# A four-group transformer layer on one core: engine programs reordered, and the router computed by tokens

### Which function is being tuned?

```python
x = x + attn(einsum('bct,bcd->bdt', x, w[subjects]), wq, wk, wv, wo)  # 32 heads of 16, rotary, causal
base   = einsum('btd,od->bto', x, W)
logits = einsum('btd,ed->bte', x, Wr) + one_hot(language) * 5.0       # 8 experts
gates  = softmax over the two largest logits, 0 elsewhere
h      = einsum('btd,erd->bter', x, A)
t      = base + 2.0 * einsum('bter,bte,eor->bto', h, gates, B)
t      = t[..., perm] in 16 blocks of 32 -> @ up (32x128) -> gelu -> @ down (128x32)
x = x + t[..., inverse of perm]
```

### What was edited?

The router's matmuls are cut by sequence slot: strip `b` holds the logits of the tokens of slot `b`, summed over the features in PSUM, and VectorE's transpose turns 32x32 blocks as it reads them. The turning product on TensorE and its PSUM bank go; the last group's banks are renumbered (`WOi`, `UNi`, not shown). The programs of the engines are reordered at the start, in the groups and at the end. In the diff, blank lines and the renumbering are left out.

```diff
             load_w("wk")
-            load_w("wv")
             sp.wait_ge(d_seq, 16)
             sp.dma_start(rows, seq_rows).then_inc(d_rows, 16)
-            load_x(1)
+            sp.wait_ge(d_w["wk"], 16)
+            load_w("wv")
             sp.wait_ge(d_rows, 16)
             sp.dma_start(wg[:, GT:TILES, :],
                          rows.rearrange("(t b) (c d) -> (b c) t d", b=BT, c=T)[:, GT:TILES, :]).then_inc(d_wgs, 16)
+            load_x(1)
...
             def router(g):
...
+                by_seq = xt[:, g % 2, :, :].rearrange("p c (t b n) -> p c t b n", t=GT, b=BT)
                 for k in range(KC):
-                    last = pe.matmul(bank(it)[T * k:T * k + T, 0:N], rT[:, k, :], xt[:, g % 2, k, :],
-                                     start=True, stop=True, skip_group_check=True)
+                    for b in range(BT):
+                        last = pe.matmul(bank(it)[T * b:T * b + T, 0:GT * T], rT[:, k, :], by_seq[:, k, :, b, :],
+                                         start=k == 0, stop=k == KC - 1, skip_group_check=True)
...
-            def turn_logits(g):
-                it = Fi(g, "LT")
-                wait_free(pe, it)
-                wait_read(pe, Fi(g, "LR"))
-                for t in range(GT):
-                    last = pe.matmul(bank(it)[:, E * t:E * t + E], lg[:, P * t:P * t + P], con("pick"),
-                                     start=True, stop=True)
-                last.then_inc(s_full(it), 1)
...
-            idle_products(16)
+            low, high = (0, 1), (2, 3)
+            idle_products(10)
             cond(0, 0)
             cond(0, 1)
-            idle_products(6)
...
             prep_b()
-            wait_w(pe, "wv")
             v(0, 0)
-            scores(0, 0)
             prep_w2(KC - 1)
             v(0, 1)
+            scores(0, 0)
             cond(1, 0)
             cond(1, 1)
             scores(0, 1)
             for g in range(G):
-                more = g + 1 < G
-                if g:
-                    router(g - 1)
+                if 0 < g < G - 1:
                     lora_down(g - 1, 0)
                     lora_down(g - 1, 1)
-                    if more:
-                        experts_base(g - 1, 0)
-                        turn_logits(g - 1)
-                    else:
-                        turn_logits(g - 1)
-                        experts_base(g - 1, 0)
-                    experts_base(g - 1, 1)
-                    experts_base(g - 1, 2)
-                    if not more:
-                        turn_gates(g - 1)
-                    experts_base(g - 1, 3)
-                if more:
+                    for c in range(KC):
+                        experts_base(g - 1, c)
                     qk(g + 1, "wq", Q, 0)
-                    if g:
-                        turn_gates(g - 1)
+                    turn_gates(g - 1)
                     qk(g + 1, "wq", Q, 1)
-                else:
+                    experts_lora(g - 1, 0)
+                    experts_lora(g - 1, 1)
+                    qk(g + 1, "wk", K_, 0)
+                    qk(g + 1, "wk", K_, 1)
+                    ffn_up(g - 1, 0)
                     for c in range(KC):
                         pv(g, 0, c)
-                if g:
-                    experts_lora(g - 1, 0)
-                    experts_lora(g - 1, 1)
-                if g == 0:
-                    pv(0, 0, 0)
-                    pv(0, 0, 1)
-                    qk(1, "wk", K_, 0)
-                    pv(0, 0, 2)
-                    pv(0, 0, 3)
-                    qk(1, "wk", K_, 1)
-                    v(1, 0)
-                    pv(0, 1, 0)
-                    pv(0, 1, 1)
-                    v(1, 1)
-                    pv(0, 1, 2)
-                    pv(0, 1, 3)
-                    wait_w(pe, "wo")
-                elif more:
-                    qk(g + 1, "wk", K_, 0)
-                    ffn_up(g - 1, 0)
-                    pv(g, 0, 0)
-                    pv(g, 0, 1)
-                    qk(g + 1, "wk", K_, 1)
                     ffn_up(g - 1, 1)
-                    pv(g, 0, 2)
-                    pv(g, 0, 3)
                     v(g + 1, 0)
+                    v(g + 1, 1)
                     ffn_down(g - 1, 0)
                     ffn_down(g - 1, 1)
-                    v(g + 1, 1)
                     for c in range(KC):
                         pv(g, 1, c)
                     ffn_down(g - 1, 2)
                     ffn_down(g - 1, 3)
+                elif g == 0:
+                    qk(1, "wq", Q, 0)
+                    qk(1, "wq", Q, 1)
+                    qk(1, "wk", K_, 0)
+                    for c in range(KC):
+                        pv(0, 0, c)
+                    qk(1, "wk", K_, 1)
+                    v(1, 0)
+                    v(1, 1)
+                    for c in range(KC):
+                        pv(0, 1, c)
+                    wait_w(pe, "wo")
                 else:
+                    lora_down(g - 1, 0)
+                    lora_down(g - 1, 1)
+                    for c in range(KC):
+                        experts_base(g - 1, c)
+                    turn_gates(g - 1)
+                    for c in range(KC):
+                        pv(g, 0, c)
+                    experts_lora(g - 1, 0)
+                    experts_lora(g - 1, 1)
                     ffn_up(g - 1, 0)
+                    for c in range(KC):
+                        pv(g, 1, c)
                     ffn_up(g - 1, 1)
-                    pv(g, 1, 0)
-                    pv(g, 1, 1)
-                    ffn_down(g - 1, 0)
-                    ffn_down(g - 1, 1)
-                    pv(g, 1, 2)
-                    pv(g, 1, 3)
-                    ffn_down(g - 1, 2)
-                    ffn_down(g - 1, 3)
...
                 wo_proj(g, 0)
                 wo_proj(g, 1)
-                if more:
-                    scores(g + 1, 1)
-                if g == 0:
-                    wait_read(pe, prep("w2", KC - 1))
-                    wait_read(pe, prep("b"))
-                    wait_w(pe, "a", 1)
-                    pe.wait_ge(d_w["r"], 16)
-                    pe.wait_ge(d_up, 16)
-                    pe.wait_ge(d_dn, 16)
-            low, high = (0, 1), (2, 3)
+                if g + 1 < G:
+                    scores(g + 1, 1, low)
+                    if g == 0:
+                        wait_read(pe, prep("w2", KC - 1))
+                        wait_read(pe, prep("b"))
+                        wait_w(pe, "a", 1)
+                        pe.wait_ge(d_w["r"], 16)
+                        pe.wait_ge(d_up, 16)
+                        pe.wait_ge(d_dn, 16)
+                    router(g)
+                    scores(g + 1, 1, high)
+            ffn_down(G - 2, 0)
+            ffn_down(G - 2, 1)
+            router(G - 1)
+            ffn_down(G - 2, 2)
+            ffn_down(G - 2, 3)
             lora_down(G - 1, 0)
-            router(G - 1)
-            experts_base(G - 1, 0, low)
-            experts_base(G - 1, 1, low)
-            turn_logits(G - 1)
             lora_down(G - 1, 1)
-            experts_base(G - 1, 0, high)
-            experts_base(G - 1, 1, high)
+            experts_base(G - 1, 0)
             turn_gates(G - 1)
+            experts_base(G - 1, 1)
+            experts_lora(G - 1, 0)
             experts_base(G - 1, 2)
-            experts_lora(G - 1, 0)
+            ffn_up(G - 1, 0)
             experts_base(G - 1, 3)
-            ffn_up(G - 1, 0)
             experts_lora(G - 1, 1)
-            ffn_up(G - 1, 1)
             ffn_down(G - 1, 0)
             ffn_down(G - 1, 1)
-            ffn_down(G - 1, 2)
-            ffn_down(G - 1, 3)
+            ffn_up(G - 1, 1)
...
             for i in range(2):
                 unpermute(0, 1, i)
                 unpermute(1, 1, i)
+            ffn_down(G - 1, 2)
+            ffn_down(G - 1, 3)
...
+            def exp_table():
+
+                sc.activation(unused[:, G - 1:G], con("pos"), ACT.Exp)
...
                 elif more:
                     h_out(g - 1)
+                    gate_exp(g - 1)
                     exp(g, 2)
-                    gate_exp(g - 1)
                     exp(g, 3)
                     gelu_table(g - 1)
                     probs_block(g, 0, 0)
+                    probs_block(g, 0, 1)
                     x2_out(g - 1, 0)
                     x2_out(g - 1, 1)
                     gelu(g - 1, 0)
-                    probs_block(g, 0, 1)
+                    probs_block(g, 1, 0)
+                    o_out(g, 0)
                     gelu(g - 1, 1)
-                    probs_block(g, 1, 0)
                     v_out(g + 1, 0)
-                    o_out(g, 0)
-                    y_out(g - 1, 0)
                     probs_block(g, 1, 1)
                     v_out(g + 1, 1)
+                    y_out(g - 1, 0)
                     o_out(g, 1)
                     y_out(g - 1, 1)
                 else:
...
                     x2_out(g - 1, 0)
                     x2_out(g - 1, 1)
```

(104 more changed lines are left out.)

### What did one profiled run look like?

The page is one execution under the profiler, slowest core; times in us unless marked ns, Lnnn a source line. Parts: engine busy times, 40 slices in busy tenths (PEclk is TensorE's granted clock), DMA queues, the critical chain, the costliest instruction groups (busy, mean ns, idle before and its releaser), DMA issues.

```text
span 219.0 us, 5965 instructions
## 1 busy us (share of the span) xinstructions
PE 201.7 (92%) x2536; PEld 175.5 (80%) x2536; DVE 148.0 (68%) x283; ACT 114.0 (52%) x188; POOL 123.2 (56%) x96
## 2 busy tenths in 40 slices
PE   4999698699999999999999999999999999896883
PEld 4989665598879899988679899886698966886753
DVE  3378799898588977874818797656598991255322
ACT  2174082692272527359953444399847776216460
POOL 6638996959795201687984003969979071640000
PEclk9999999999999999999999999999999999999999
DMA  6699952200001050000044320000245000260002
GB/s 198 220 352 309 364 207 99 80 20 3 0 3 52 3 191 0 4 0 4 0 49 52 113 82 0 3 3 0 24 50 123 6 0 3 28 71 0 0 3 96
DMA packets 10858, 15.43 MB, mean 70 GB/s; under 512 B 2288, under 2 KB 6544, under 8 KB 10832
## 3 DMA queue, kind: packets, MB, share of 16 engines
q1 hardware_dynamic: 8384, 11.99, 16.3%
q0 software_dynamic: 2160, 3.05, 8.3%
q10 hardware_dynamic: 288, 0.01, 0.1%
HBM read 11.25 MB, written 3.80 MB: 69 GB/s over the span
## 4 chain that ended last, share of the span: by engine, by line
PE 77%; DVE 7%; DMA 5%; issue 4%; ACT 3%; POOL 3%; POOLq 0%; DVEq 0%
PE ps_A L586 10%; PE ps_F L586 9%; PE ps_A L588 9%; PE ps_A L587 9%; PE ps_F L587 8%; PE ps_F L588 8%; PE ps_S L692 6%; PE ps_F L782 5%; DMA act<-in_L_attn_wk 3%; PE ps_A L618 3%; PE ps_S L670 2%; PE ps_S L797 2%; PE ps_F L810 2%; PE ps_A L692 2%; DVE wvT L1208 2%
## 5 line engine op out<-in xcount | busy, mean ns | idle before, releaser
L970 ACT ACTIVATE pbd<-pr 32x512 f32<-32x512 f32 x56 | 35.3, 630 | 5.9 <-DVE pr L1302 5.2
L528 POOL TENSOR_TENSOR pr<-pr,small 128x512 f32<-128x512 f32 x16 | 17.5, 1110 | 35.4 <-DVE small L1296 35.4
L467 POOL TENSOR_TENSOR rot<-rot,cst 128x512 f32<-128x512 f32 x14 | 19.1, 1361 | 14.9 <-DVE rot L1252 14.8
L508 POOL DMA_INDIRECT out<-y,row_at x12 | 19.4, 1620 | 8.7 <-ACT y L970 6.0
L1054 ACT ACTIVATE act<-ps_F 128x512 f32<-128x512 f32 x32 | 16.5, 603 | 11.7 <-PE ps_F L782 11.7
L1274 DVE TENSOR_TENSOR kbd<-kr,cst 128x512 f32<-128x512 f32 x16 | 20.6, 1316 | 2.4 <-POOL kr L471 2.4
L482 POOL TENSOR_TENSOR kbd<-kr,cst 128x512 f32<-128x512 f32 x16 | 20.1, 1282 | 2.1 <-PE ps_F L595 2.0
L586 PE MATMUL ps_A<-xc,wqT 128*128 128x256 f32 x64 | 18.2, 285 | 1.7 <-DVE xc L1220 1.7
L586 PE MATMUL ps_F<-xc,woT 128*128 128x256 f32 x64 | 18.3, 286 | 0.7 <-DVE xc L1201 0.7
L1014 ACT ACTIVATE pr<-pr 128x512 f32<-128x512 f32 x16 | 10.0, 631 | 16.4 <-DVE pr L1288 16.3
L586 PE MATMUL ps_A<-xc,wkT 128*128 128x256 f32 x64 | 18.3, 286 | 0.0
(11 more groups left out here) (176 smaller groups left out, 602.8 us busy)
## 6 DMA issues: line engine op xcount, KB each, us to landing
xs<-in_x SPq DMA_DIRECT2D x4, 512.0 KB, 6.1
xt<-in_xT SPq DMA_DIRECT2D x4, 512.0 KB, 3.6
out<-xt SPq DMA_DIRECT2D x3, 512.0 KB, 3.0
pbd<-in_L_attn_wq SPq DMA_DIRECT2D x2, 512.0 KB, 4.3
act<-in_L_attn_wk SPq DMA_DIRECT2D x1, 1024.0 KB, 6.0
act<-in_L_attn_wv SPq DMA_DIRECT2D x1, 1024.0 KB, 8.9
act<-in_L_attn_wo SPq DMA_DIRECT2D x1, 1024.0 KB, 8.6
out<-xt SPq DMA_DIRECT2D x2, 256.0 KB, 2.2
```

The lines of the kernel that those rows point to most:

```text
L467: pool.tensor_tensor(rv, rv, con("sin").unsqueeze(1).to_broadcast([P, 2 * N // T, T]), ALU.mult).then_inc(rot_sin, 1)
L508: pool.indirect_dma_start(out=out, out_offset=bass.IndirectOffsetOnAxis(ap=row_at[:, g, c:c + 1], axis=0), in_=y[:, c, :], in_offset=None, ...
L528: pool.tensor_tensor(pr[:, i, :, :], pr[:, i, :, :], mx[:, i, :].unsqueeze(2).to_broadcast([P, NH // 2, T]), ALU.mult).then_inc(normed, 1)
L970: return sc.activation(dst, src, ACT.Copy)
```

### How fast was the old version?

| | |
|---|---|
| median of 3 runs | 220.28 us (220.14 to 223.4) |
| the profiled execution, its own time | 220.77 us |
| its span in the trace | 219.0 us |
| TensorE busy (matmul) | 201.7 us, 92% |
| VectorE busy | 148.0 us, 68% |
| GpSimd busy | 123.2 us, 56% |
| ScalarE busy | 114.0 us, 52% |
| share of TensorE in the chain that ended last | 77% |
| granted TensorE clock | 9 of 9 tenths shown in every slice |

### What was predicted before the run?

TensorE was taken to bound the kernel, busy 46.98 of 47 us from 68 to 115 us. The sum was 220.3 - 0.5 (router) - 4.5 (end) - 2.0 (start) = 213.3 us, range 210.0 to 217.0.

### Faster or slower?

The kernel now needs 1.2% more time.

The changed kernel took 224.42 us (median of 10 runs, 223.99 to 225.91), and the kernel before, run beside it, 223.04 us (220.14 to 224.0): a ratio of 1.0125, 95% interval 1.0076 to 1.0175. It is slower by about 1.2%, where 213.3 us had been forecast. The kernel before itself varies with the granted clock of TensorE: it took 220.23 us in an execution at 1.000 and 222.75 us in one at 0.985, so the 220.28 us that the forecast started from is near its time at the full clock. Ratios leave out executions more than 1.5% above the fastest of their kernel; medians and ranges hold all of them.

What follows compares the result with a forecast made beforehand.

Steps and rivals of the forecast that it cites:

- The router stays at its price, and the turning product goes, -0.5 us: Router and turning products, four groups: router between 0.64 and 0.9 us, turning products' 0.35 us per group gone; net about -0.5 us.
- The new end gains 4.5 us: End: 1.9 us gate wait, 0.7 before the projection, 0.4 smaller waits, about 1.5 from unpermutation during the last gelus.
- the wait ahead of the last output projection: End: the last output projection's 0.67 us wait goes, as the products ahead of it move; counted as 0.7 us.
- The start gains 2 us: Start: earlier first blocks and a value-weight load off the key weights' queues recover about TensorE's 1.9 us w2b gather wait.
- A new order wins nothing in the full stretch: From 68 to 115 us, TensorE busy 46.98 of 47 us: a new order alone wins nothing, only removed products do.
- the strongest way to lose: Full stretch: ScalarE's new order delays TensorE some 2 us in each of two middle groups, start gains nothing; about 219 us.

### Why was the prediction wrong?

The main cause of the outcome: the new order of the start and of the two middle groups made TensorE wait for ScalarE and VectorE, and this cost more than the router and the new end won. With the old start put back alone, the kernel took 220.70 us instead of 224.42, and with the old middle on top of that 216.80 us.

Each of these kernels was run beside the kernel before. The ratios are 1.0125 for the whole change, 0.9931 with the old start, 0.9764 with the old start and middle, and 0.9883 for the router by tokens alone; one hundredth is 2.2 us. So the parts are:

| part, us | by ratios | by medians |
|---|---|---|
| router by tokens | -2.6 | -1.9 |
| new end, eight columns missing | -2.6 | -4.1 |
| new middle | +3.7 | +3.9 |
| new start | +4.3 | +3.7 |
| together | +2.8 | +1.6 |

The signs agree, the sizes are sure to a few us only: the 95% intervals of the ratios are 0.8 to 2.2 hundredths wide. The medians of different kernels come from runs at different times. Single traced executions (224.2, 218.6 and 216.1 us of span) give the start 5.6 us and the middle 2.5. Of the 11.1 us between the forecast of 213.3 us and the result, 2.8 are the starting point, 220.28 us against 223.04 in the runs beside the changed kernel; most of the rest is the start, where 2.0 us of gain became a loss, and the middle, which was put at nothing.

- *The router stays at its price, and the turning product goes, -0.5 us.* Right in direction, too small in size. The forecast allowed the router 0.9 us; it took 0.65 us against 0.64, and each middle stage fell by the turning product's 0.35 us. The router alone won 1.9 us by the medians and 2.6 by the ratio, more than four turning products (4 x 0.35 = 1.4 us); where the rest comes from was not isolated.
- *The new end gains 4.5 us.* Right in mechanism, and in size as far as the runs tell. From the output projection of group 2 to the end of the span it was 60.3 us in the trace and is 56.3; two turning products that went are part of this. The wait of 1.90 us for the gates is gone, and half of the unpermutation runs ahead of the last down products. One term failed: the wait ahead of the last output projection was to go with its 0.7 us, and 0.45 us of it is left; TensorE also waits 1.5 us there for blocks of probabilities from GpSimd.
- *The start gains 2 us.* This is the step that failed. It took TensorE's 1.9 us wait for a gather as time to be won, and looked at when data lands, not at how the new order of TensorE fits the unchanged order of ScalarE. The gather came no earlier: its last part was issued at 19.52 us instead of 19.45. The wait vanished because TensorE reached the first product behind it later, at 27.28 us instead of 26.79. Then a new wait came. With the first scores moved behind the second value product, the copy that frees that product's bank stood behind an exponential that needs those scores. TensorE waited 2.75 us, and its granted clock stood at 0.5 from 41 to 51 us: 32 conditioning products took 3.68 us instead of 2.00. Exchanging the copy and the exponential alone gave back 1.6 us by the medians and 2.3 by the ratios; then TensorE waited 1.17 us for VectorE's maxima. The number of filler products, cut at the start, was not priced at all. And the first conditioning products did not start earlier (9.46 us against 9.45): TensorE waited 2.15 us for VectorE, which waited for another gather.
- *A new order wins nothing in the full stretch*, so it was put at zero. It cost: each of the two middle stages is 1.2 to 1.3 us longer. Putting the order back takes 1.0 us from each (47.15 to 46.14 and 45.20 to 44.20 us), eight missing columns, told below, cost 0.6, and the turning product that is gone gives 0.35 back. The forecast named this as the strongest way to lose, at 2 us in each of two groups. It was right as a mechanism, and left out of the sum. In the new order TensorE waited 1.1 us in each middle group for a block of ScalarE's probabilities; with that block moved forward the stages stayed as they were (47.15 and 45.22 us), and TensorE waited 1.36 us for ScalarE's next copy.
- *Not seen at all: dropping eight columns of a constant tile.* All tiles allocated behind it moved, weight loads went from 188 to 191 or 192 ns, and 48 products of the output projection from 5.93 to 6.01 us. With eight unused columns put back, the two middle stages fell from 46.14 and 44.20 to 45.55 and 43.54 us, and the median from 216.80 to 216.16 us.

How the clock acts here: in the changed kernel it fell to 0.50, which is 1.2 GHz, after TensorE had stood idle for 2.75 us and rose after it had been busy again for nearly 10 us. The Trainium skill, "TensorE: Matmul & The Clock Gate", Part 1, "What's actually happening", says that the throttled state is the default and that activity releases it. The trace agrees, with 0.50 in the stretch behind the wait and 1.00 from 51 us on. A long wait is not the only thing seen ahead of a fall: with the router by tokens alone, the clock stood at 0.50 from 183 to 186 us, and TensorE's longest wait in the 10 us before was 0.37 us. The old start is not free of falls either: with start and middle put back, the clock was 0.50 from 29 to 32 us, behind a wait of 2.04 us for the gather. What the changed kernel's first fall costs, from 10 to 17 us, is not settled: with the filler products put back it was gone, the median was 224.40 us against 224.42, and the traced span 1.0 us shorter.

Open: which of loads, VectorE's order and TensorE's order makes up the rest of the start's loss, which moves of the middle make ScalarE late, and how much of the difference between medians and traces is the clock, were not separated further.

### What carries over to other kernels?

An order that is moved on one engine must be followed through every other engine's order: look for an operation that now stands behind one whose input comes later than it did, and for the products that wait for the bank it frees. A wait can also vanish without a gain, when the engine that waited comes later: look at when the awaited data was issued and when the next product started. Where one engine is full, a new order of the others has little to win and can cost, so a reorder that is meant for the ends is best tried there alone: here the end and the router without the start and the middle took 216.80 us, the whole change 224.42. When one constant leaves a tile, check the pace of the products behind it.

### What did the runs show of the hardware?

Eight columns of a tile of constants changed the pace of the large products: with the tile eight columns (32 bytes per partition) narrower, weight loads took 191 to 192 ns instead of 188 and 48 products of 256 columns 6.01 us instead of 5.93; with eight unused columns back, 188 ns and 5.93 us. The columns move every tile allocated behind them, so the place of a tile in SBUF is the likely reason; which tile's address it is, was not tried. Thirty-two records of 64 columns in four column strips took 0.65 us, as long as eight of 256 columns in the same strips (0.64 us), so the cut to short pieces cost nothing there. VectorE's block transpose out of PSUM took 0.24 to 0.25 us for 128x64, the copy of 128x256 that it replaced 0.41 to 0.42 us.
